# A transformer block kernel: where the feed-forward statistics, one low part and one GpSimd subtraction stand

## The chip, the cores and the metric

The kernel runs on one core of one Trainium2 chip. The metric is the device time of one execution in microseconds (us). Engines are called by the names of the profile: PE is TensorE, DVE is VectorE, ACT is ScalarE, POOL is GpSimd, SP issues most of the transfers.

## What is computed

x holds 128 sequences of 32 tokens with 128 features; cond gives one row of 128 conditions for each sequence. Cut to what matters, the reference is:

```python
ada = (c @ W_ada + b_ada)[:, None, :]
shift1, scale1, gate1, shift2, scale2, gate2 = jnp.split(ada, 6, axis=-1)
h = _layernorm(x) * (1.0 + scale1) + shift1
...
x = x + gate1 * attn_out
h = _layernorm(x) * (1.0 + scale2) + shift2
ff = jax.nn.gelu(h @ W1 + b1, approximate=False) @ W2 + b2
return x + gate2 * ff
```

Left out is softmax attention over each sequence with 16 heads of width 8, and the product with Wo. D_FF is 512. Everything is float32.

## The kernel before

The tokens are cut into NS = 8 tiles of T = 512 tokens (4 groups of 128). Each tile passes the layer norm twice, so there are UNITS = 16 units: unit u < 8 is the first norm of tile u, unit u = 8 + t the second norm (the feed-forward one) of tile t. A unit's norm goes over three engines:

- DVE takes `bn_stats` of the four groups of the tile (L917), four `bn_aggr` (L926) and, outside units 5 to 11, adds eps to the variance (L930). `later_stats(u, t)` does all that for unit u of tile t, after a wait for the tile's attention sum (`x2_ready`); `finish_stats` is its second half.
- POOL raises the variance to -1/2 (`rstd_units`, L280), subtracts the mean (`less_mean`, L314) and multiplies by rstd (`times_rstd`, L320). The last two together are `normalize(u)`.
- PE transposes (`xn_transposes`, L423), DVE multiplies with the scale condition (`scale_h`, L938, units 10 to 15), POOL adds the shift condition (`shift`, L333), ACT rounds to the high part h_hi (`high_of_h`, L807) and POOL subtracts to get the low part h_lo (`low_of_h`, L337).

A product of the feed-forward part is three matmuls: weights' low part by h_hi, high part by h_hi, high part by h_lo. `up(t, c)` (L430, L431, L433) makes column block c = 0 to 3 of the hidden layer of tile t; the first two need h_hi of unit 8 + t, the third needs its h_lo. ACT takes gelu twice from the bank, once into hid_hi (L817) and once into hid (L818); DVE subtracts them into hid_lo (`low_of_hid(t, c)`, L1003); `down(t, c)` (L545, L546, L548) adds block c into the result, and its third matmul (L548) needs hid_lo. When `down(t, 3)` is done, DVE applies the gate (`gate2(t)`, L998), PE transposes back (L559), and DVE adds to x (`add_feed(t)`, L1012). Then SP stores the tile.

Every engine works through a list that is written out by hand and in order; semaphores alone tie the lists together, so a wait at the head of a list holds all that stands behind it. The attention part is `attend(t)` on every engine, the feed-forward part `feed(t)`. In `feed(t)` of DVE stand, in this order: low_of_hid(t, 0), gate2(t-1), low_of_hid(t, 1), (t, 2), add_feed(t-1), low_of_hid(t, 3), scale_h of unit t + 10, and for t below 4 the statistics of unit 12 + t. In `feed(t)` of POOL: shift of unit t + 10, rstd of unit t + 12, low_of_h of unit t + 10, normalize of unit t + 12. PE's `feed(t)`:

```python
for c in range(FC):
    up(t, c)
    if c < 2:
        down(t - 1, c + 2)
    if c == 3:
        branch2_transposes(t - 1)
    if c >= 2:
        down(t, c - 2)
if t < NS - 2:
    xn_transposes(t + 2 + NS)
```

ACT's `feed(t)` is the gelu pairs of c = 0 to 3, with high_of_h of unit t + 9 behind the second pair.

The last gate of the attention part is `gate1(NS - 1)` (L989); its input is the output projection of the last tile (L521).

Of the kernel before, what the change touches and what calls it, by code (L numbers as in the profile page):

```python
# [12 lines left out]
def dit_block(nc, x, cond, W_ada, b_ada, Wq, bq, Wk, bk, Wv, bv, Wo, bo, W1, b1, W2, b2, out):  # L13
# [11 lines left out]
    NS = GROUPS // SB  # L25
# [16 lines left out]
    with ExitStack() as ctx:  # L42
# [101 lines left out]
        def ada(r, t):  # L144
            return adaT[:, r, t * BS:(t + 1) * BS].unsqueeze(2).to_broadcast([D, BS, N])
# [7 lines left out]
        def per_batch(ap):  # L153
            return ap.rearrange("p (b q) -> p b q", q=N)
# [4 lines left out]
        def groups_of(t):  # L159
            return slice(t * SB, (t + 1) * SB)  # L160
# [15 lines left out]
        UNITS = 2 * NS  # L176
# [90 lines left out]
        def _(pool):  # L267
# [15 lines left out]
            def rstd_units(*units):  # L283
                for u in units:
                    c = groups_of(u % NS)
                    if u in EPS_POOL:
                        pool.wait_ge(mv_ready, u + 2)
                        pool.tensor_scalar(var[:, c], mv[:, c, 1], EPS, None, ALU.add).then_inc(pool_var_ready, 1)
                        rstd_of(c, pool_var_ready, u + 1 - EPS_POOL.start)
                    elif u < EPS_POOL.start:  # L290
                        rstd_of(c, var_ready, u + 2)
                    else:
                        rstd_of(c, var_ready, u + 2 - len(EPS_POOL))
# [22 lines left out]
            def times_rstd(u):  # L316
                _, xn3, c = halves_of_xn(u)
                pool.wait_ge(xn_sub, u)
                pool.wait_ge(rstd_ready, u + 2)
                pool.tensor_tensor(xn3, xn3, along_features(rstd[:, c]), ALU.mult).then_inc(xn_ready, 1)  # L320

            def normalize(u):
                less_mean(u)
                times_rstd(u)

            def shift(u):
                h = per_batch(hT[u % 2][:, :])
                if u in COPIED:
                    pool.wait_ge(h_raw, u - 2)
                    pool.tensor_tensor(h, h, ada(SCALE2 if u >= NS else SCALE1, u % NS),  # L330
                                   ALU.mult).then_inc(h_scaled, 1)
                pool.wait_ge(h_scaled, u)
                pool.tensor_tensor(h, h, ada(SHIFT2 if u >= NS else SHIFT1, u % NS), ALU.add).then_inc(h_ready, 1)  # L333

            def low_of_h(u):
                pool.wait_ge(hhi_ready, u - 1)
                pool.tensor_tensor(h_lo[u % 2][:, :], hT[u % 2][:, :], h_hi[u % 2][:, :],  # L337
                                   ALU.subtract).then_inc(hlo_ready, 1)
# [60 lines left out]
            def feed(t):  # L399
                if t == 0:  # L400
                    normalize(NS + 3)
                shift(t + 10)
                if t + 12 < UNITS:
                    rstd_units(t + 12)
                low_of_h(t + 10)
                if t + 12 < UNITS:
                    normalize(t + 12)

            for t in range(NS - 2):
                feed(t)  # L410
# [504 lines left out]
        def _(dve):  # L915
            def group_stats(t, j):
                nc.vector.bn_stats(bn[:, t * SB + j:t * SB + j + 1, :],  # L917
                                   x_sb[:, t * T + j * D:t * T + (j + 1) * D]).then_inc(bn_done, 1)

            def finish_stats(u):  # L920
                c = groups_of(u % NS)
                dve.wait_ge(bn_done, (u + 1) * SB)
                if u >= NS:
                    dve.wait_ge(xn_ready, u - NS)
                for g in range(c.start, c.stop):
                    last = nc.vector.bn_aggr(mv[:, g, :], bn[:, g, :])  # L926
                last.then_inc(mv_ready, 1)
                if u not in EPS_POOL:
                    dve.wait_ge(mv_ready, u + 2)
                    nc.vector.tensor_scalar(var[:, c], mv[:, c, 1], EPS, None, ALU.add).then_inc(var_ready, 1)  # L930

            def scale_h(u):
                dve.wait_ge(xnT_ps, u)
                if u < 4:
                    dve.wait_ge(v_ps, u - 1)
                else:
                    dve.wait_ge(hlo_ready, u - 3)
                nc.vector.tensor_tensor(per_batch(hT[u % 2][:, :]), per_batch(ps_x[:, :]),  # L938
                                        ada(SCALE2 if u >= NS else SCALE1, u % NS), ALU.mult).then_inc(h_scaled, 1)
# [43 lines left out]
            def gate1(t):  # L983
                dve.wait_ge(wo_ps, t + 1)
                if t:
                    dve.wait_ge(zT_ps, t)
                else:
                    dve.wait_ge(ada_ready, 2)
                nc.vector.scalar_tensor_tensor(per_batch(zT[:, :]), per_batch(ps_b[:, :]), obias[:, :],  # L989
                                               ada(GATE1, t), ALU.add, ALU.mult).then_inc(z_ready, 1)  # L990

            def gate2(t):
                dve.wait_ge(w2_ps, t * FC + FC)
                if t:
                    dve.wait_ge(z2T_ps, t)
                else:
                    dve.wait_ge(zT_ps, NS)
                nc.vector.scalar_tensor_tensor(per_batch(zT[:, :]), per_batch(ps_w[t % 2]), biasT[:, F2_B:F2_B + 1],  # L998
                                               ada(GATE2, t), ALU.add, ALU.mult).then_inc(z2_ready, 1)

            def low_of_hid(t, c):
                dve.wait_ge(hid_ready, t * FC + c + 1)
                nc.vector.tensor_tensor(hid_lo[:, c, :], hid[:, c, :], hid_hi[:, c, :],  # L1003
                                        ALU.subtract).then_inc(hid_lo_ready, 1)
# [5 lines left out]
            def add_feed(t):  # L1010
                dve.wait_ge(z2T_ps, t + 1)
                nc.vector.tensor_tensor(tokens(t), ps_b[:, :], tokens(t), ALU.add).then_inc(y_ready, 1)  # L1012
# [133 lines left out]
            def later_stats(u, t):  # L1146
                dve.wait_ge(x2_ready, t + 1)
                for j in range(SB):
                    group_stats(t, j)
                finish_stats(u)  # L1150
# [5 lines left out]
            normalize_heads(PAIRS - 1)  # L1156
            low_of_hid(0, 2)
            low_of_hid(0, 3)
            gate1(NS - 1)
            low_of_hid(1, 0)  # L1160
            add_attention(NS - 1)

            def feed(t):
                if t > 1:
                    low_of_hid(t, 0)
                gate2(t - 1)
                low_of_hid(t, 1)
                low_of_hid(t, 2)
                add_feed(t - 1)
                low_of_hid(t, 3)  # L1170
                if t < NS - 2:
                    scale_h(t + 2 + NS)
                if t < 4:
                    later_stats(UNITS - 4 + t, NS - 4 + t)

            for t in range(1, NS):
                feed(t)
# [35 lines left out]
```

## Time and profile before

| | us |
|---|---|
| median of 3 runs | 159.41 |
| lowest, highest | 157.31, 753.84 |
| the profiled execution's own time | 157.37 |
| its span, first to last instruction | 155.6 |

| engine | busy us | share of the span |
|---|---|---|
| PE | 142.5 | 92% |
| DVE | 135.2 | 87% |
| ACT | 116.5 | 75% |
| POOL | 109.0 | 70% |

The span is what the trace shows; the time of an execution has 1.8 us around it here. Rows of a timeline begin with the start and the duration in us; a duration includes what the instruction was held up after its start. Idle time of the engine before the row stands in brackets with what ended it. A row of busy time by stretch has the stretch, its length, the busy us of PE, PEld (PE's weight loads), DVE, ACT and POOL with their instructions in brackets, the granted clock, the share of the DMA engines, and GB/s.

### The profile page before, as it was taken

How to read it: one execution, taken by the hardware profiler on the slowest of the kernel's cores; microseconds unless marked ns; L12 is line 12 of the kernel's file. 1: busy time of each engine (PE TensorE's matmuls, PEld its weight loads, DVE VectorE, ACT ScalarE, POOL GpSimd, SP SyncE). 2: the span in 40 equal slices, each digit the busy share in tenths (PEclk: the TensorE clock that was granted, in tenths of full speed). 3: DMA queues.
4: the chain of work that ended last, by engine and by line, in shares of the span. 5: the costliest groups of instructions: out<-in, count | busy, mean ns of one | idle time of the engine just before them, and what ended most of it. 6: DMA issues, size and time to landing. Idle time of an engine off the chain costs nothing.

```text
span 155.6 us, 5420 instructions
## 1 busy us (share of the span) xinstructions
PE 142.5 (92%) x2135; PEld 105.4 (68%) x2135; DVE 135.2 (87%) x303; ACT 116.5 (75%) x191; POOL 109.0 (70%) x117
## 2 busy tenths in 40 slices
PE   5977779978999999989999899999989999999992
PEld 4843356755777767777686777676868677888861
DVE  4997997897799899989999999967999999966863
ACT  1889836866877878878888468998697967798950
POOL 8789997546584785837977879965489999837000
PEclk9999999999999999999999999999999999999999
DMA  4960263074544564455445300000012020201213
GB/s 133 283 177 2 60 155 80 0 159 125 99 112 92 91 152 84 82 152 92 86 95 84 86 6 0 0 4 0 9 60 72 0 67 0 67 16 55 67 49 88
DMA packets 13543, 11.83 MB, mean 76 GB/s; under 512 B 1855, under 2 KB 11342, under 8 KB 13518
## 3 DMA queue, kind: packets, MB, share of 16 engines
q1 hardware_dynamic: 12158, 10.24, 28.5%
q10 hardware_dynamic: 1360, 1.25, 2.7%
q8 instruction: 17, 0.28, 0.8%
q14 instruction: 8, 0.07, 0.1%
HBM read 3.35 MB, written 2.10 MB: 35 GB/s over the span
## 4 chain that ended last, share of the span: by engine, by line
PE 64%; DVE 12%; issue 6%; ACT 5%; POOL 4%; ACTq 3%; DMA 2%; SPq 1%; DVEq 0%; POOLq 0%
PE ps_s L475 9%; PE ps_o L503 6%; DVE hid_lo L1003 6%; PE ps_p L489 6%; PE ps_b L521 4%; PE ps_x L489 3%; ACTq L191 3%; PE ps_q L430 2%; PE ps_q L433 2%; PE ps_q L431 2%; PE ps_p L548 2%; PE ps_b L527 2%; PE ps_b L516 2%; PE ps_k L423 2%; PE ps_k L430 2%
## 5 line engine op out<-in xcount | busy, mean ns | idle before, releaser
L1003 DVE TENSOR_TENSOR hid_lo<-hid,hid_hi 128x512 fp32r<-128x512 f32 x32 | 27.6, 871 | 4.0 <-ACT hid L818 3.8
L337 POOL TENSOR_TENSOR h_lo<-hT,h_hi 128x512 fp32r<-128x512 f32 x14 | 18.8, 1344 | 11.8 <-ACT h_hi L807 11.8
L954 DVE TENSOR_REDUCE smax<-ps_s 128x32 f32<-128x1024 f32 x16 | 19.6, 1223 | 3.5 <-PE ps_s L475 3.2
L333 POOL TENSOR_TENSOR hT<-hT,adaT 128x512 f32<-128x512 f32 x15 | 17.2, 1146 | 5.4 <-DVE hT L938 4.9
L961 DVE TENSOR_TENSOR sdif<-ps_s,smax 128x1024 f32<-128x1024 f32 x16 | 19.6, 1222 | 0.5
L280 POOL TENSOR_TENSOR rstd<-var,minus_half 128x4 f32<-128x4 f32 (+1 forms) x17 | 18.4, 1084 | 1.9 <-DVE var L930 0.7
L793 ACT ACTIVATE probT<-ps_p 128x512 f32<-128x512 f32 x19 | 11.4, 598 | 11.1 <-PE ps_p L489 10.9
L475 PE MATMUL ps_s<-kexp,qT 64*32 64x256 f32 x512 | 17.6, 382 | 2.3 <-issue 0.9
L786 ACT ACTIVATE prob<-sdif 128x1024 f32<-128x1024 f32 x16 | 17.0, 1060 | 2.3 <-DVE sdif L961 2.3
L320 POOL TENSOR_TENSOR xn<-xn,rstd 128x512 f32<-128x512 f32 x15 | 17.3, 1156 | 1.1
L314 POOL TENSOR_TENSOR xn<-x_sb,mv 128x512 f32<-128x512 f32 x15 | 17.0, 1135 | 0.0
L330 POOL TENSOR_TENSOR hT<-hT,adaT 128x512 f32<-128x512 f32 x7 | 7.4, 1052 | 12.7 <-ACT hT L772 12.7
L503 PEld LDWEIGHTS ps_o<-vexp,probT 128*32 128x32 f32 x1024 | 10.6, 109 | 6.5 <-issue 4.7
L917 DVE BATCH_NORM_STATS2 bn<-x_sb 128x6 f32<-128x128 f32 x64 | 14.0, 274 | 0.5 <-DMA x_sb<-in_x_dram 0.5
L489 PE MATMUL ps_p<-ident,prob 128*128 128x128 f32 x76 | 12.3, 285 | 1.6 <-ACT probT L793 1.5
L489 PEld LDWEIGHTS ps_p<-ident,prob 128*128 128x128 f32 x76 | 8.0, 140 | 8.4 <-issue 7.8
L503 PE MATMUL ps_o<-vexp,probT 128*32 128x36 f32 x1024 | 12.4, 199 | 0.0
L817 ACT ACTIVATE hid_hi<-ps_s,biasT 128x512 fp32r<-128x512 f32 x16 | 11.0, 689 | 1.6 <-PE ps_s L433 1.3
L475 PEld LDWEIGHTS ps_s<-kexp,qT 64*32 64x32 f32 x512 | 8.4, 106 | 5.6 <-issue 2.8
L807 ACT ACTIVATE h_hi<-hT 128x512 fp32r<-128x512 f32 x14 | 8.8, 629 | 3.9 <-issue 2.1
L818 ACT ACTIVATE hid<-ps_s,biasT 128x512 f32<-128x512 f32 x16 | 11.0, 690 | 0.0
L793 ACT ACTIVATE probT<-ps_x 128x512 f32<-128x512 f32 x13 | 7.8, 600 | 2.9 <-PE ps_x L489 2.9
(179 smaller groups left out, 380.9 us busy)
## 6 DMA issues: line engine op xcount, KB each, us to landing
kexp<-kTm SPq DMA_DIRECT2D x49, 64.0 KB
vexp<-vx SPq DMA_DIRECT2D x32, 72.0 KB, 2.5
x_sb<-in_x_dram SPq DMA_DIRECT2D x7, 256.0 KB, 3.9
out_dram<-x_sb SPq DMA_DIRECT2D x7, 256.0 KB, 2.3
w_sb<-in_L_cond_W_dram SPq DMA_DIRECT2D x2, 256.0 KB, 3.2
kexp<-kTm ACTq DMA_DIRECT2D x7, 64.0 KB
x_sb<-in_x_dram SPq DMA_DIRECT2D x2, 128.0 KB, 2.8
wada_sb<-in_L_cond_W_ada_dram ACTq DMA_DIRECT2D x1, 256.0 KB, 3.8
```

The lines of the kernel that those rows point to most:

```text
L280: pool.tensor_tensor(rstd[:, c], var[:, c], minus_half[:, 0:c.stop - c.start], ALU.pow).then_inc(rstd_ready, 1)
L314: pool.tensor_tensor(xn3, x3, along_features(mv[:, c, 0]), ALU.subtract).then_inc(xn_sub, 1)
L320: pool.tensor_tensor(xn3, xn3, along_features(rstd[:, c]), ALU.mult).then_inc(xn_ready, 1)
L333: pool.tensor_tensor(h, h, ada(SHIFT2 if u >= NS else SHIFT1, u % NS), ALU.add).then_inc(h_ready, 1)
L337: pool.tensor_tensor(h_lo[u % 2][:, :], hT[u % 2][:, :], h_hi[u % 2][:, :], ALU.subtract).then_inc(hlo_ready, 1)
L475: last = nc.tensor.matmul(ps_s[b * N:(b + 1) * N, o:o + HR * N], qT[p][rows, q], kexp[p][rows, :, q], start=True, stop=True)
L489: last = nc.tensor.transpose(bank[:, g * P:(g + 1) * P], prob[n % 2][:, o:o + P], ident[:, :])
L503: last = nc.tensor.matmul(ps_o[b * N:(b + 1) * N, o:o + Q4 * VW], probT[n % 2][:, j, g * P + b * N:g * P + (b + 1) * N], vexp[p][:, :, ((n ...
L793: nc.scalar.activation(probT[n % 2][:, j, :], bank[:, :], ACT.Copy).then_inc(probT_ready, 1)
L954: nc.vector.tensor_reduce(smax[n % 2][:, :], pair_heads(ps_s), axis=AX.X, op=ALU.max).then_inc(max_ready, 1)
L961: nc.vector.tensor_tensor(pair_heads(sdif[n % 2]), pair_heads(ps_s), smax[n % 2][:, :].unsqueeze(2).to_broadcast([P, 2 * H, N]), ALU.subtr ...
L1003: nc.vector.tensor_tensor(hid_lo[:, c, :], hid[:, c, :], hid_hi[:, c, :], ALU.subtract).then_inc(hid_lo_ready, 1)
```

## The change

DVE: the statistics of unit 13 (`later_stats(UNITS - 3, NS - 3)`) go from the end of feed(1) to before the last gate1, those of unit 14 are cut in two halves at the ends of feed(1) and feed(2), those of unit 15 stay at the end of feed(3). In each feed low_of_hid(t + 1, 0) now stands ahead of the statistics, in place of behind them at the start of the next feed. POOL: low_of_h of unit t + 10 now stands ahead of the rstd of unit t + 12.

```diff
@@ -400,10 +400,9 @@
                 if t == 0:
                     normalize(NS + 3)
                 shift(t + 10)
+                low_of_h(t + 10)
                 if t + 12 < UNITS:
                     rstd_units(t + 12)
-                low_of_h(t + 10)
-                if t + 12 < UNITS:
                     normalize(t + 12)
 
             for t in range(NS - 2):
@@ -1156,13 +1155,12 @@
             normalize_heads(PAIRS - 1)
             low_of_hid(0, 2)
             low_of_hid(0, 3)
+            later_stats(UNITS - 3, NS - 3)
             gate1(NS - 1)
             low_of_hid(1, 0)
             add_attention(NS - 1)
 
             def feed(t):
-                if t > 1:
-                    low_of_hid(t, 0)
                 gate2(t - 1)
                 low_of_hid(t, 1)
                 low_of_hid(t, 2)
@@ -1170,8 +1168,18 @@
                 low_of_hid(t, 3)
                 if t < NS - 2:
                     scale_h(t + 2 + NS)
-                if t < 4:
-                    later_stats(UNITS - 4 + t, NS - 4 + t)
+                if t + 1 < NS:
+                    low_of_hid(t + 1, 0)
+                if t == 1:
+                    dve.wait_ge(x2_ready, NS - 1)
+                    group_stats(NS - 2, 0)
+                    group_stats(NS - 2, 1)
+                if t == 2:
+                    group_stats(NS - 2, 2)
+                    group_stats(NS - 2, 3)
+                    finish_stats(UNITS - 2)
+                if t == 3:
+                    later_stats(UNITS - 1, NS - 1)
 
             for t in range(1, NS):
                 feed(t)
```

The changed kernel is one line shorter ahead of these places, so its DVE lines are numbered one lower. On DVE, around the last gate1 (zT<-ps_b) and the first gate2 (zT<-ps_p), there stood before:

```order
L1003 TENSOR_TENSOR hid_lo<-hid,hid_hi 128x512 x2
L989 SCALAR_TENSOR_TENSOR zT<-ps_b,obias,adaT 128x512
L1003 TENSOR_TENSOR hid_lo<-hid,hid_hi 128x512
L1008 TENSOR_TENSOR x_sb<-ps_b,x_sb 128x512
L998 SCALAR_TENSOR_TENSOR zT<-ps_p,biasT,adaT 128x512
```

And at the same place of the changed kernel:

```order
L1002 TENSOR_TENSOR hid_lo<-hid,hid_hi 128x512 x2
L916 BN_STATS bn<-x_sb 128x6 x4
L925 BN_AGGR mv<-bn 128x2 x4
L929 TENSOR_SCALAR var<-mv 128x4
L988 SCALAR_TENSOR_TENSOR zT<-ps_b,obias,adaT 128x512
L1002 TENSOR_TENSOR hid_lo<-hid,hid_hi 128x512
```

The statistics of unit 13 came in ahead of gate1. On DVE, from scale_h in feed(1) (hT<-ps_x) to the gate2 of feed(2) (zT<-ps_o), before:

```order
L938 TENSOR_TENSOR hT<-ps_x,adaT 128x512
L917 BN_STATS bn<-x_sb 128x6 x4
L926 BN_AGGR mv<-bn 128x2 x4
L930 TENSOR_SCALAR var<-mv 128x4
L1003 TENSOR_TENSOR hid_lo<-hid,hid_hi 128x512
L998 SCALAR_TENSOR_TENSOR zT<-ps_o,biasT,adaT 128x512
```

And now, on to the statistics at the end of feed(2):

```order
L937 TENSOR_TENSOR hT<-ps_x,adaT 128x512
L1002 TENSOR_TENSOR hid_lo<-hid,hid_hi 128x512
L916 BN_STATS bn<-x_sb 128x6 x2
L997 SCALAR_TENSOR_TENSOR zT<-ps_o,biasT,adaT 128x512
L1002 TENSOR_TENSOR hid_lo<-hid,hid_hi 128x512 x2
L1011 TENSOR_TENSOR x_sb<-ps_b,x_sb 128x512
L1002 TENSOR_TENSOR hid_lo<-hid,hid_hi 128x512
L937 TENSOR_TENSOR hT<-ps_x,adaT 128x512
L1002 TENSOR_TENSOR hid_lo<-hid,hid_hi 128x512
L916 BN_STATS bn<-x_sb 128x6 x2
L925 BN_AGGR mv<-bn 128x2 x4
L929 TENSOR_SCALAR var<-mv 128x4
```

The low part of block 0 passed the statistics, and what is left between scale_h and gate2 in feed(1) is two `bn_stats`. On POOL, one feed from shift to the next shift, before:

```order
L333 TENSOR_TENSOR hT<-hT,adaT 128x512
L280 TENSOR_TENSOR rstd<-var,minus_half 128x4
L337 TENSOR_TENSOR h_lo<-hT,h_hi 128x512
L314 TENSOR_TENSOR xn<-x_sb,mv 128x512
L320 TENSOR_TENSOR xn<-xn,rstd 128x512
```

And now:

```order
L333 TENSOR_TENSOR hT<-hT,adaT 128x512
L337 TENSOR_TENSOR h_lo<-hT,h_hi 128x512
L280 TENSOR_TENSOR rstd<-var,minus_half 128x4
L314 TENSOR_TENSOR xn<-x_sb,mv 128x512
L320 TENSOR_TENSOR xn<-xn,rstd 128x512
```

h_lo changed places with rstd, and so stands directly behind the shift whose result ACT must round first. PE, ACT and SP keep their lists.

## Rows read from the trace of the kernel before

**Rows 1.** Busy time by stretch, gate2 to gate2: from feed(2), feed(4), feed(5).

```profile
114.81:121.81 7.00, 6.67 (x32) 5.21 (x32) 6.93 (x17) 5.41 (x10) 6.76 (x6) 1.00 0.13 40
...
128.81:134.68 5.87, 5.74 (x29) 4.80 (x30) 5.87 (x9) 4.62 (x9) 5.79 (x5) 1.00 0.16 45
134.68:140.86 6.18, 6.18 (x33) 5.13 (x32) 4.75 (x8) 5.29 (x10) 3.01 (x3) 1.00 0.14 42
```

**Rows 2.** Who waited for whom, 112.9 to 135.7 us: us in total, times, longest.

```profile
POOL hT L333 <- DVE hT L938: 2.4, 1, 2.4
PEld ps_p L548 <- DVE hid_lo L1003: 1.6, 2, 0.8
PEld ps_o L548 <- DVE hid_lo L1003: 0.7, 1, 0.7
POOL rstd L280 <- DVE var L930: 0.7, 3, 0.3
```

**Rows 3.** Timeline of POOL: one feed whole, and the shift of unit 14.

```profile
112.98 1.05 POOL L333 TENSOR_TENSOR hT<-hT,adaT 128x512 f32<-128x512 f32 x1 [2.43 <-DVE hT L938]
114.38 1.39 POOL L280 TENSOR_TENSOR rstd<-var,minus_half 128x4 f32<-128x4 f32 x1 [0.35 <-DVE var L930]
115.75 1.55 POOL L337 TENSOR_TENSOR h_lo<-hT,h_hi 128x512 fp32r<-128x512 f32 x1
117.26 1.50 POOL L314 TENSOR_TENSOR xn<-x_sb,mv 128x512 f32<-128x512 f32 x1
118.83 1.37 POOL L320 TENSOR_TENSOR xn<-xn,rstd 128x512 f32<-128x512 f32 x1
120.16 1.05 POOL L333 TENSOR_TENSOR hT<-hT,adaT 128x512 f32<-128x512 f32 x1
...
134.17 1.49 POOL L333 TENSOR_TENSOR hT<-hT,adaT 128x512 f32<-128x512 f32 x1
```

**Rows 4.** POOL alone, elsewhere: the same operations with no low part of DVE beside them.

```profile
96.01 1.04 POOL L320 TENSOR_TENSOR xn<-xn,rstd 128x512 f32<-128x512 f32 x1
97.33 1.04 POOL L280 TENSOR_TENSOR rstd<-var,minus_half 128x4 f32<-128x4 f32 x1
108.05 1.05 POOL L314 TENSOR_TENSOR xn<-x_sb,mv 128x512 f32<-128x512 f32 x1
```

**Rows 5.** Timeline of DVE in the same feed.

```profile
112.82 0.85 DVE L917 BATCH_NORM_STATS2 bn<-x_sb 128x6 f32<-128x128 f32 x4
114.21 0.69 DVE L1003 TENSOR_TENSOR hid_lo<-hid,hid_hi 128x512 fp32r<-128x512 f32 x1
115.47 2.38 DVE L1003 TENSOR_TENSOR hid_lo<-hid,hid_hi 128x512 fp32r<-128x512 f32 x2
118.37 0.93 DVE L1003 TENSOR_TENSOR hid_lo<-hid,hid_hi 128x512 fp32r<-128x512 f32 x1
```

**Rows 6.** L1003 of DVE, 116 to 117.8 us: durations in ns, min/median/max, and starts.

```profile
L1003 DVE TENSOR_TENSOR hid_lo<-hid,hid_hi x2: 682/1228/1775, 115.5 to 116.1; 128x512 fp32r<-128x512 f32 x2
```

**Rows 7.** Timeline of PE: the first matmuls of feed(5) and feed(6), the third of feed(6).

```profile
131.47 0.48 PE L430 MATMUL ps_k<-h_hi,w_lo 128*128 128x512 f32 x1
...
137.83 0.48 PE L430 MATMUL ps_k<-h_hi,w_lo 128*128 128x512 f32 x1
...
138.37 0.40 PE L433 MATMUL ps_k<-h_lo,w_hi 128*128 128x512 f32 x1
```

**Rows 8.** Timeline of DVE: the last gate1.

```profile
105.55 0.75 DVE L989 SCALAR_TENSOR_TENSOR zT<-ps_b,obias,adaT 128x512 f32<-128x512 f32 x1 [1.90 <-PE ps_b L521]
```

**Rows 9.** Timelines of ACT and POOL: h_hi and h_lo of unit 14.

```profile
135.69 0.64 ACT L807 ACTIVATE h_hi<-hT 128x512 fp32r<-128x512 f32 x1 [0.61 <-POOL hT L333]
136.41 1.29 POOL L337 TENSOR_TENSOR h_lo<-hT,h_hi 128x512 fp32r<-128x512 f32 x1 [0.74 <-ACT h_hi L807]
```

**Rows 10.** Timeline of POOL in feed(0).

```profile
106.81 1.30 POOL L337 TENSOR_TENSOR h_lo<-hT,h_hi 128x512 fp32r<-128x512 f32 x1 [3.01 <-ACT h_hi L807]
...
109.19 1.37 POOL L320 TENSOR_TENSOR xn<-xn,rstd 128x512 f32<-128x512 f32 x1
```

## The prediction

> **What bounds the kernel now.** I read the table of the engines' busy time first (PE 92%, DVE 87%, POOL 70%), which names no bound, then the busy time by stretch for the feed-forward part, which is where the change is made, then the table of waits, and last the timelines of POOL and DVE side by side.
>
> The stretches from gate2 to gate2 show two kinds of feed [rows 1]. From the gate2 of feed(2) to that of feed(3), with statistics between, it is 7.00 us; the two stretches from the gate2 of feed(4) on, without statistics, take 5.87 and 6.18 us. In the long one DVE is busy 6.93 us and POOL 6.76 us of 7.00, PE 6.67. In the last one all of PE's 6.18 us are full while DVE and POOL have room. So the end of the kernel is PE's own pace, and the middle is not: something holds PE there.
>
> The table of waits names DVE: the third matmul of down(t, 0) waits for hid_lo three times, 2.3 us of weight-load idle in all [rows 2]. That is the low part that stands behind the statistics, and it is what the change attacks. But a wait names only the last releaser. DVE's and POOL's timelines show that these two hold each other up. POOL runs from 112.98 to 134.17 us, three periods of shift to shift, 21.19 us or 7.06 each, with almost no idle time [rows 3]. Its operations take 1.39 (rstd), 1.50 (mean) and 1.37 us (multiply) there, and 1.04, 1.05 and 1.04 where no low part of DVE is beside them [rows 3, 4]; h_lo takes 1.55 against 1.29 [rows 3, 9]. From the other side, the low part of block 2, started at 116.07 within POOL's h_lo (115.75 to 117.30), took 1.775 us where its neighbour took 0.682, and ended 0.55 us after POOL's h_lo did [rows 3, 5, 6]. So these two kinds of instruction exclude each other. `bn_stats` does not: four of them, 112.82 to 113.67, ran beside a POOL shift that took its 1.05 us, with nothing longer on either side [rows 3, 5].
>
> POOL's period is therefore a sum: 5.47 us of work alone (shift 1.05, rstd 1.04, h_lo 1.29, mean 1.05, multiply 1.04), 1.39 us pushed in by DVE's four low parts (0.35 + 0.26 + 0.45 + 0.33, each the difference of the two durations above), and 0.23 us waited for var (0.7 us over three times [rows 2]). That makes 7.09, against the 7.06 measured. POOL is full; PE's hold-up of 0.64 us (7.00 less 6.36, where 6.36 is PE's feed(5) without any wait, 131.47 to 137.83 [rows 7]) is slack that DVE could give back, but POOL must feed h_lo to the next up.
>
> **The change part by part.**
>
> Statistics of unit 13 ahead of gate1. They cost 1.39 us (from 112.82, the first `bn_stats`, to 114.21, the low part behind them [rows 5]). DVE idles 1.90 us ahead of gate1, until the output projection [rows 8]. So 1.39 us goes into 1.90 us of idle time and costs nothing; what hides it is PE's way to out_project. Whatever is not covered would land on gate1 one to one, at most 1.39 us if the idle time were gone; I take 0, with 0.5 us to spare. The added wait (for the attention sum of tile 5) is long met. Behind it stand gate1 and the low part (1, 0).
>
> Low part (t+1, 0) ahead of the statistics. It is the same instruction, 1.39 us earlier, and ends before the third matmul of down needs it. This removes PE's hold-up: at most 3 x 0.64 = 1.9 us if nothing else is late.
>
> Statistics of unit 14 in halves. The work is the same, 8 small instructions and one for var; feed(1) has some 0.45 us in place of 1.39, feed(2) some 0.95. gate2(1) can start 0.9 us earlier. DVE is relieved by 1.39 us in all over feeds 1 to 3, since one unit left for idle time.
>
> POOL's swap. This is the part that speaks against the change. h_lo now stands directly behind shift, but must wait for ACT's h_hi between them. The trace shows what that costs when nothing fills it: 0.74 us, at 136.41, where the rstd was absent already [rows 9]. Before, the 1.39 us of rstd covered it. The var wait goes, since var is now early. So the new period is 5.47 + 0.74 plus what DVE pushes in. Four low parts pushed 1.39; if one of them falls into the gap of 0.74, three push 1.05. Bounds: 7.26 and 7.60 us. Against 7.06 that is +0.20 to +0.54 per period, or +0.6 to +1.6 over the three periods from the shift of unit 11 to that of unit 14. Nothing says which, so I take the middle, +0.37 each, +1.1 us. What is gained in return is that h_lo itself comes some 1.2 us earlier behind its own shift (0.74 + 1.29 after it, in place of 1.39 + 0.35 + 1.55) in the feeds of units 11 to 13. For unit 14 nothing is gained, since no rstd stood between there before either.
>
> The start of this chain, 112.98, hangs on DVE's scale_h. In feed(0) h_lo of unit 10 is at 106.81, waiting for h_hi [rows 10]; rstd and normalize of unit 12 now come after it: 108.1 + 3.1 + 0.7 pushed = 111.9, ahead of 112.98. Hidden, but the low part (1, 3) of DVE, just ahead of scale_h, can now meet the end of POOL's multiply: 0 to 0.3 us later, and I take 0.1.
>
> What reaches the end. The shift of unit 14 moves from 134.17 to 135.4; its h_lo was ready at 136.41 + 1.29 = 137.70 and is needed at 138.37 [rows 7, 9], a slack of 0.67 us. From the third matmul of up(6, 0) on PE runs full to its end, so what is late there is late at the end. The sum: 1.1 + 0.1 - 0.67 = +0.5 us. PE, no longer stopped by DVE in feeds 2 to 4, arrives early and waits for h_lo in feeds 5 or 6. The profiled execution took 157.37 us (span 155.6, 1.8 around it), so I forecast 157.9 us. The median of the three runs shown is 159.41 and its lowest 157.31; the profiled execution stands by the lowest, so a median of a few runs can lie up to 2 us above my number for a reason that has nothing to do with the change.
>
> One row of the exclusion needs a second look. The low part of block 1 started at 115.47 while POOL's rstd ran until 115.77, and took 0.682 us, as if nothing were there [rows 3, 6]. The sum above counts nothing for a low part on the tail of an rstd, by that row.
>
> The page "SBUF — State Buffer" of the Trainium skill, section "Who interferes with whom", states a lock: a VectorE instruction with two inputs in SBUF and a GpSimd instruction that reads SBUF keep each other out for the whole instruction, whoever starts first. By that rule the 1.775 us row agrees and the rstd row doesn't; if it held to the end of an rstd here, three low parts would take some 0.25 us more each, and the sum would be 158.6 us.
>
> **The rivals.**
>
> Faster, POOL's gap filled. DVE's low parts all find POOL idle while it waits for h_hi, or ACT's h_hi is so early that the gap is small; then the period stays near 6.6 to 6.9 us and PE's hold-up of 1.9 us comes back in good part. It would be full at 157.37 - 1.9 = 155.5, and I price it at two thirds of that, 156.1 us. For it: DVE has 1.39 us less in these feeds, which is real relief. Against it: with 5.47 + 0.74 a period of 6.9 leaves 0.7 us for four low parts, where before each pushed 0.35.
>
> No change. The gain and the loss cancel, the slack of 0.67 us takes the longer period: 157.4 us. For it: the lower bound of the period, +0.20 each, makes +0.6, within the slack.
>
> Slower. ACT works in order and stands at h_hi until the shift is done; a late shift then holds the gelu of blocks 2 and 3, these hold the low parts, and they hold gate2 and scale_h, so that the next shift is later again. It decides from the point where shift starts more than about 1.3 us later than ACT reaches h_hi. Priced with the upper bound of the period 0.3 at the start, and for the circle 0.2 per feed, a third of the 0.61 us that ACT stood there before [rows 9]: 1.6 + 0.3 + 0.6 - 0.67 = +1.8, 159.2 us. For it: with PE earlier and POOL later, ACT will wait at h_hi longer than that.
>
> Slower, rstd whole. A low part that starts within an rstd is held to its end, like any other: the tail of 0.30 us (115.47 to 115.77) and the 0.55 us after it make 0.85 in place of 0.68, and up to 0.92 where the low part starts a little earlier; some 0.25 us on DVE in each of three feeds: 157.9 + 0.75 = 158.6 us. Against it stands the row above. It is the lock of the Trainium skill's page "SBUF — State Buffer" taken to the letter.
>
> **How the numbers follow.** Forecast (+0.1 to +1.1) 0.40; faster 0.22; no change (within 0.1 either way, or a small gain) 0.18; rstd whole 0.07; slower by the circle 0.13. The likeliest case gives 157.9, its own range 157.5 to 158.5. The range 156.2 to 159.5 takes in most of the faster and of the slower case. 2%, about what a measurement of this kernel can tell from no change, is 3.1 us. No gain can be over the 1.9 us of PE's hold-up, so faster by over 2% gets 0.03; a loss of 3.1 us needs the circle at twice its price: 0.06.
>
> **What would show it.** Right: between shift and h_lo on POOL a wait of about 0.7 us for ACT's h_hi in each feed; shift to shift 7.25 to 7.6 us; no wait of down's third matmul for hid_lo in feeds 2 to 4; instead PE waits for h_lo or h_hi at the start of feed(5) or feed(6), and the shift of unit 14 starts at 135 to 136 us. Also, gate1 still at 105.5 us. Wrong: shift to shift at 6.8 us or less (then it is faster), gate1 late by more than 0.1 us, or var late for rstd of unit 14 or 15.

## The result, and the profile after

The changed kernel took 158.78 us (median of 6 runs), the kernel before 159.91 us in its 6 runs. Those hold disturbed ones (156.72 to 753.84), so the medians mislead and the comparison is the ratio without them: 1.0112, 95% interval 1.0066 to 1.0157. That is slower by 1.1%, which is inside 2% but clear of zero. The prediction had 157.9 us, +0.5 us on the profiled 157.37. Two later measurements of the same code gave 0.9987 (0.9957 to 1.0017) and 1.0026 (0.9997 to 1.0054). So the first question is which part of the 1.1% is the change.

The profiled execution took 158.90 us with a span of 157.1, 1.5 us more than before. Busy time from the start of the last gate1 to the end of the last addition to x, first before, then after (the columns are those of [rows 1]):

```profile
105.55:153.26 47.71, 45.56 (x221) 35.74 (x219) 42.24 (x80) 36.53 (x60) 29.60 (x22) 1.00 0.13 39
```

```profile
106.49:154.73 48.24, 45.41 (x221) 35.79 (x219) 38.51 (x71) 35.56 (x60) 30.14 (x23) 1.00 0.13 39
```

I call this stretch the stage. It grew by 0.53 us. The other 0.94 us stand ahead of gate1, where no list differs but for the statistics of unit 13, and those did not delay it. Timeline of DVE after:

```profile
104.49 0.86 DVE L916 BATCH_NORM_STATS2 bn<-x_sb 128x6 f32<-128x128 f32 x4
105.39 0.38 DVE L925 BATCH_NORM_AGGREGATE mv<-bn 128x2 f32<-128x6 f32 x4
105.80 0.17 DVE L929 TENSOR_SCALAR var<-mv 128x4 f32<-128x4 f32 x1
106.49 0.75 DVE L988 SCALAR_TENSOR_TENSOR zT<-ps_b,obias,adaT 128x512 f32<-128x512 f32 x1 [0.52 <-PE ps_b L520]
```

The 1.90 us of idle time of [rows 8] are 0.52 now, and PE still ends them. What came in far ahead of that is one pause of PE in the middle of a group of value matmuls, in the first attention feeds (timeline of PE):

```profile
26.67 0.32 PE L502 MATMUL ps_o<-vexp,probT 128*32 128x36 f32 x10 [1.69 <-issue]
```

"Issue" means that PE waited for nothing that the profile shows as a semaphore. With the ten of this row the group has its 64 matmuls, so no record is missing in the pause.

POOL after, which answers to [rows 3] and [rows 9]:

```profile
113.85 1.43 POOL L333 TENSOR_TENSOR hT<-hT,adaT 128x512 f32<-128x512 f32 x1 [1.23 <-DVE hT L937]
116.02 1.28 POOL L337 TENSOR_TENSOR h_lo<-hT,h_hi 128x512 fp32r<-128x512 f32 x1 [0.74 <-ACT h_hi L806]
117.26 1.47 POOL L280 TENSOR_TENSOR rstd<-var,minus_half 128x4 f32<-128x4 f32 x1
118.71 1.25 POOL L314 TENSOR_TENSOR xn<-x_sb,mv 128x512 f32<-128x512 f32 x1
120.03 1.48 POOL L320 TENSOR_TENSOR xn<-xn,rstd 128x512 f32<-128x512 f32 x1
121.48 1.06 POOL L333 TENSOR_TENSOR hT<-hT,adaT 128x512 f32<-128x512 f32 x1
...
128.64 1.04 POOL L333 TENSOR_TENSOR hT<-hT,adaT 128x512 f32<-128x512 f32 x1
...
136.17 1.49 POOL L333 TENSOR_TENSOR hT<-hT,adaT 128x512 f32<-128x512 f32 x1
```

Shift to shift is 7.63, 7.16 and 7.53 us, 22.32 in all, where it was 21.19. The wait of 0.74 us for h_hi is in each. The chain of work that ended last runs over POOL and ACT alone from 113.85 to 139.69 us, where before it ran over DVE from 107.98 to 128.90. A part of it after:

```profile
128.68 1.02 POOL hT L333
129.72 0.64 ACT h_hi L806
130.43 1.69 POOL h_lo L337
132.11 1.43 POOL rstd L280
```

And PE and DVE:

```profile
139.73 0.50 PE L432 MATMUL ps_k<-h_lo,w_hi 128*128 128x512 f32 x1 [0.56 <-POOL h_lo L337]
```

```profile
129.01 0.70 DVE L929 TENSOR_SCALAR var<-mv 128x4 f32<-128x4 f32 x1
129.63 0.74 DVE L997 SCALAR_TENSOR_TENSOR zT<-ps_o,biasT,adaT 128x512 f32<-128x512 f32 x1
130.29 0.67 DVE L1002 TENSOR_TENSOR hid_lo<-hid,hid_hi 128x512 fp32r<-128x512 f32 x1
```

PE waits for h_lo in up(6, 0), where it did not before. The DVE rows are new: var of unit 15 took 0.70 us where it takes 0.17, because POOL's shift ran from 128.64 to 129.68, and gate2 stood behind it. The low part behind gate2 then began 0.14 us ahead of POOL's h_lo (130.43), which took 1.69 us in place of 1.29.

### The profile page after: what moved, and what is told of

Read it like the earlier page. It is cut to its first block, busy times and chain, and to the rows that moved or that the text cites. A ratio compares the mean times of both kernels' runs of the same rounds, so it can differ in the third digit from the quotient of the medians.

```text
span 157.1 us, 5420 instructions
## 1 busy us (share of the span) xinstructions
PE 143.3 (91%) x2135; PEld 105.9 (67%) x2135; DVE 132.7 (84%) x303; ACT 115.8 (74%) x191; POOL 108.1 (69%) x117
## 4 chain that ended last, share of the span: by engine, by line
PE 56%; POOL 19%; ACT 8%; issue 6%; DVE 5%; ACTq 3%; DMA 2%; POOLq 0%
PE ps_s L474 9%; PE ps_o L502 7%; PE ps_p L488 6%; PE ps_b L520 4%; POOL hT L333 4%; POOL rstd L280 4%; POOL h_lo L337 4%; POOL xn L320 3%; PE ps_x L488 3%; POOL xn L314 3%; ACTq L191 3%; PE ps_q L429 2%; PE ps_q L432 2%; PE ps_q L430 2%; PE ps_b L526 2%
## 5 line engine op out<-in xcount | busy, mean ns | idle before, releaser
L1002 DVE TENSOR_TENSOR hid_lo<-hid,hid_hi 128x512 fp32r<-128x512 f32 x32 | 24.8, 776 | 8.5 <-ACT hid L817 8.3
L474 PE MATMUL ps_s<-kexp,qT 64*32 64x256 f32 x512 | 18.3, 382 | 2.3 <-issue 0.8
L314 POOL TENSOR_TENSOR xn<-x_sb,mv 128x512 f32<-128x512 f32 x15 | 16.4, 1094 | 0.0
```

What stands on the lines that cost most here:

```text
L314: pool.tensor_tensor(xn3, x3, along_features(mv[:, c, 0]), ALU.subtract).then_inc(xn_sub, 1)
L474: last = nc.tensor.matmul(ps_s[b * N:(b + 1) * N, o:o + HR * N], qT[p][rows, q], kexp[p][rows, :, q], start=True, stop=True)
```

## The experiments

All are ratios to the kernel before, measured beside it. "Stage" is the length of the stretch above in the profiled execution, "periods" are POOL's shift to shift from unit 11 to 14, all in us.

| kernel | ratio (95%) | stage | periods |
|---|---|---|---|
| before | | 47.71 | 7.18, 7.00, 7.01 |
| before_again | 1.0007 (0.997, 1.0044) | 48.14 | 7.18, 7.00, 7.00 |
| after | 1.0112 (1.0066, 1.0157) | 48.24 | 7.63, 7.16, 7.53 |
| after_again | 0.9987 (0.9957, 1.0017) | 48.24 | 7.65, 7.16, 7.53 |
| after_third | 1.0026 (0.9997, 1.0054) | 48.24 | 7.64, 7.14, 7.53 |
| pool_swap | 0.9978 (0.9942, 1.0015) | 47.81 | 6.93, 6.94, 6.93 |
| after_low_back | 0.9974 (0.9934, 1.0014) | 47.84 | 6.93, 6.94, 6.93 |
| low_first_only | 0.9985 (0.9951, 1.0019) | 47.92 | 7.19, 7.25, 7.25 |
| stats13_only | 1.0027 (0.9984, 1.007) | 47.95 | 6.98, 7.01, 6.99 |
| dve_only | 0.9925 (0.9891, 0.9959) | 46.90 | 6.54, 6.87, 7.25 |
| pool_ahead | 0.9916 (0.9878, 0.9954) | 46.31 | 6.44, 6.32, 6.87 |
| before_light | 0.9912 (0.9874, 0.9949) | 46.47 | 6.75, 6.75, 6.75 |
| after_light | 1.0067 (1.0021, 1.0113) | 48.53 | 6.82, 7.34, 7.78 |
| dve_only_light | 0.9926 (0.9893, 0.9959) | 46.90 | 6.82, 7.44, 6.76 |

**The same two kernels again.** after_again and after_third are the changed kernel, before_again the kernel before, unchanged.

> The changed kernel once more. Its profiled execution began the last gate1 at 106.49 us, before at 105.55, though no list differs ahead of it; PE stood 1.69 us there within one group of value matmuls. Theory 1, chance of one execution: the stall is absent or elsewhere, gate1 starts at 105.0 to 105.9, the span is 156.2 +- 0.3 and the ratio to before about 1.004. Theory 2, the shifted code itself: the stall stands at the same place again, gate1 at 106.3 or later, ratio 1.009 or more. Both: from gate1 to the end of the last x_sb addition 48.2 us against 47.7 before.

> The kernel before once more, as a null: ratio 1.000 within 0.004. Theory 1 (chance) expects that gate1 starts anywhere from 105.0 to 106.5 in such profiles; theory 2 (code) expects 105.5 again. From gate1 to the end of the last x_sb addition 47.7 us, POOL's shift to shift 7.0 to 7.2 us.

> The changed kernel a third time, since the first measurement gave 1.0112 and the second 0.9987. From gate1 to the last addition it must be 48.2 us again (48.24 both times), against 47.7 or 48.1 before, which is +0.1 to +0.5 us. If the 0.9 us ahead of gate1 came by chance of its executions, the ratio is 0.999 to 1.004; if it belongs to the code, 1.007 or more.

The stage is 48.24 us in all three executions of the changed kernel, so that part is fixed. What lies ahead of it is not: gate1 began at 106.49, 105.27 and 104.62 us, and the pause at 26.67 us was gone in both repeats. A pause of the same kind stood at the same place in the profiles of stats13_only (1.68 us) and after_light (1.90), and another of 0.97 to 1.15 us, ended at 86 to 88 us, in after_again, stats13_only and before_light; no kernel here has another order than the others ahead of 100 us. One thing goes with the first pause. In these three profiles the DMA queue that the page calls "q8 instruction" moved its first block since 10 us at 24.2 to 24.5 us, 0.6 to 0.9 us ahead of the pause; in the other eleven profiles, without this pause, that block came at 18 to 19 or 22 to 23 us. That points to program code that arrived late, in some executions and not in others of the same kernel; it is a coincidence in time and not shown to be the cause. So the 0.94 us of the first profile did not come back with the changed kernel, and the second and third ratios say the same of the times. Whether the first ratio of 1.0112 came from this alone stays open: it rests on 6 runs a side, the others on 12 and 35.

before_again showed something else. Its stage is 0.43 us longer than that of the first profile, in the same code. Timelines of DVE and POOL, first of before, then of before_again:

```profile
140.11 0.69 DVE L1003 TENSOR_TENSOR hid_lo<-hid,hid_hi 128x512 fp32r<-128x512 f32 x1
...
140.12 1.59 POOL L333 TENSOR_TENSOR hT<-hT,adaT 128x512 f32<-128x512 f32 x1 [2.43 <-DVE hT L938]
```

```profile
139.70 1.59 DVE L1003 TENSOR_TENSOR hid_lo<-hid,hid_hi 128x512 fp32r<-128x512 f32 x1
...
139.68 1.05 POOL L333 TENSOR_TENSOR hT<-hT,adaT 128x512 f32<-128x512 f32 x1 [2.43 <-DVE hT L938]
```

A low part of DVE and a shift of POOL begin within 0.02 us of each other, and whichever is first keeps the other out. When POOL wins, the low part takes 1.59 us in place of 0.69, and gate2 waits behind it. Up to there the two executions are alike: the shift of unit 14 starts 28.62 and 28.61 us after gate1. stats13_only has the same near tie (POOL 141.60, DVE 141.62) and the same 1.59 us. Against the two profiles of before the change costs 0.53 or 0.10 us of stage.

**POOL's swap alone.**

```diff
-                if t + 12 < UNITS:
-                    rstd_units(t + 12)
                 low_of_h(t + 10)
                 if t + 12 < UNITS:
+                    rstd_units(t + 12)
                     normalize(t + 12)
```

> The kernel before with POOL's swap alone (h_lo ahead of rstd). Theory: the swap alone lengthens POOL's period, shift to shift 7.2 to 7.6 us, with a wait of 0.74 us for h_hi in each feed; since DVE holds PE as before, the end of the kernel moves by 0 to +0.6 us. Rival (the loss belongs to DVE's part, the swap is harmless or a gain, since h_lo comes earlier behind its shift): period at or below 7.1, end -0.5 to 0 us.

The wait of 0.74 us is in every feed, and yet the period fell to 6.93 us. That is the rival's outcome for the period, and it refutes my account of the swap. The profiled execution of this run had a granted clock of 0.97 from 30 to 80 us and began gate1 late, at 107.30; from 104 us on the clock was 1.00, and its periods are the same as those of after_low_back. Timeline of POOL in pool_swap:

```profile
114.64 1.05 POOL L333 TENSOR_TENSOR hT<-hT,adaT 128x512 f32<-128x512 f32 x1 [1.23 <-DVE hT L937]
116.44 1.29 POOL L337 TENSOR_TENSOR h_lo<-hT,h_hi 128x512 fp32r<-128x512 f32 x1 [0.74 <-ACT h_hi L806]
117.68 1.46 POOL L280 TENSOR_TENSOR rstd<-var,minus_half 128x4 f32<-128x4 f32 x1
119.12 1.04 POOL L314 TENSOR_TENSOR xn<-x_sb,mv 128x512 f32<-128x512 f32 x1
120.24 1.37 POOL L320 TENSOR_TENSOR xn<-xn,rstd 128x512 f32<-128x512 f32 x1
```

And of DVE:

```profile
115.86 0.69 DVE L1002 TENSOR_TENSOR hid_lo<-hid,hid_hi 128x512 fp32r<-128x512 f32 x1
116.47 0.74 DVE L997 SCALAR_TENSOR_TENSOR zT<-ps_o,biasT,adaT 128x512 f32<-128x512 f32 x1
117.13 1.74 DVE L1002 TENSOR_TENSOR hid_lo<-hid,hid_hi 128x512 fp32r<-128x512 f32 x2
```

The low part of block 0, behind the statistics, ran from 115.86 to 116.55 in POOL's wait, which ended at 116.44, and h_lo took its 1.29 us all the same. The four low parts lengthen only two of POOL's operations: rstd (+0.42) and multiply (+0.33). 5.47 + 0.74 + 0.75 = 6.96, against the 6.93 measured.

**DVE's part alone** is the changed kernel with POOL's order of before (the diff above, reversed, on the changed kernel).

> The changed kernel with POOL's order of before: DVE's three moves alone. Theory: rstd covers the wait for h_hi again, the period falls to 6.8 to 6.9 us since no var is waited for, PE's hold-up goes in part, and gate1 to the end is 0.6 to 1.2 us shorter than before (46.5 to 47.1 us). Rival (DVE's moves bring the loss): gate1 to the end 48.0 us or more, shift to shift over 7.1.

It is faster than before, 0.9925, and by 0.8 us of stage against the first profile of before (1.2 against the second), in the middle of what was expected. So DVE's three moves are a gain that POOL's swap takes away. The period was wrong in detail: 6.54, 6.87 and 7.25, not an even 6.8.

**The low part back in place.**

```diff
@@ the changed kernel, DVE, feed(t)
+                if t > 1:
+                    low_of_hid(t, 0)
                 gate2(t - 1)
...
-                if t + 1 < NS:
-                    low_of_hid(t + 1, 0)
```

> The changed kernel with low part (t, 0) back at the start of its feed, behind the statistics; POOL's swap and the moved and halved statistics stay. If the loss of the full change needs swap and early low part together (early low part and var meet h_lo or shift on POOL, and gate2 waits behind them), this is 47.4 to 47.9 us from gate1 to the last addition and the period 6.9 to 7.1 us. If the swap alone makes POOL's period long, as predicted (7.26 to 7.60 us), it stays at 48.2 or above.

47.84 and 6.93: without the early low part the loss is gone, as it is without the swap (dve_only). Each alone leaves the stage between the two profiles of before (pool_swap 47.81, low_first_only 47.92); both, with the moved statistics, make 48.24. Whether the two suffice without the moved statistics was not tried.

The stage hides a part of this, as it holds what happens at 140 us: in pool_swap and after_low_back, as in before_again, POOL's shift began first there and the low part took 1.45 and 1.42 us. The start of the shift of unit 14 after that of gate1 lies ahead of it: 28.61 and 28.62 us before, 28.14 in pool_swap, 28.13 in after_low_back, 29.11 in low_first_only, 28.08 in dve_only, 29.66 to 29.69 in the changed kernel. By that measure the swap alone gains 0.48 us, the early low part alone loses 0.49 (and has it back at the end, with 47.92 us of stage), and the changed kernel loses 1.06. Only the changed kernel and the one before have more than one profile; theirs agree in this measure within 0.03 us.

**The early low part alone**, on the kernel before:

```diff
-                if t > 1:
-                    low_of_hid(t, 0)
                 gate2(t - 1)
...
+                if t + 1 < NS:
+                    low_of_hid(t + 1, 0)
                 if t < 4:
                     later_stats(UNITS - 4 + t, NS - 4 + t)
```

> The kernel before with only low part (t+1, 0) ahead of the statistics of each feed. By the prediction's account this alone ends PE's hold-up, but POOL stays full: shift to shift 7.0 to 7.2 us, gate1 to the last addition 47.6 to 48.3 us, no gain. Rival, the hold-up of PE was the bound: 46.8 us or less.

As expected, no gain: 0.9985. POOL's period is 7.19 to 7.25, and PE's wait for hid_lo has only changed its name. From the table of waits, 112.5 to 135.3 us:

```profile
PEld ps_b L559 <- DVE zT L998: 2.7, 3, 1.1
PE ps_b L559 <- DVE zT L998: 1.5, 3, 0.7
```

The transposes behind gate2 are late now, as gate2 still stands behind the statistics.

**The statistics of unit 13 alone**, on the kernel before:

```diff
             low_of_hid(0, 3)
+            later_stats(UNITS - 3, NS - 3)
             gate1(NS - 1)
...
-                if t < 4:
+                if 1 < t < 4:
                     later_stats(UNITS - 4 + t, NS - 4 + t)
```

> The kernel before with the statistics of unit 13 ahead of gate1 and nothing else. Both theories: gate1 is not delayed (idle before it about 0.5 us), scale_h to gate2(1) is 1.4 us shorter. Theory (POOL full from the shift of unit 11 on): only the first var wait and one period shorten, gate1 to the last addition 0 to 0.5 us less than before (47.2 to 47.9). Rival (this move is the whole gain of the DVE part): 0.8 us less or more.

Its stage is 47.95, the ratio 1.0027 with an interval that holds 1. The gain of dve_only is thus not in one of these two moves. Whether the halves are what joins them was not tried.

**Lighter POOL.** In three kernels less_mean and times_rstd of units 12 to 15 work on one column in place of 128; they leave out most of the second norm of tiles 4 to 7.

```diff
+                if u > 11:
+                    pool.tensor_tensor(xn3[:, :, 0:1], x3[:, :, 0:1], mv[:, c, 0:1], ALU.subtract).then_inc(xn_sub, 1)
+                    return
...
+                if u > 11:
+                    xn3 = xn3[:, :, 0:1]
+                    pool.tensor_tensor(xn3, xn3, rstd[:, c].unsqueeze(2), ALU.mult).then_inc(xn_ready, 1)
+                    return
```

> The kernel before with POOL's normalize of units 12 to 15 cut to one column of 128 per group (it leaves out most of the second norm of tiles 4 to 7), which takes about 2 us of 5.5 off each of POOL's periods. Theory 1, POOL is full and sets the pace of feeds 2 to 4: shift to shift falls from 7.0 to about 6.4 to 6.7, gate1 to the last addition from 47.7 - 48.1 to 46.3 - 46.9 us. Theory 2, the chain over scale_h, ACT and the low parts sets it, and POOL's fullness follows from that: under 0.5 us gained.

> The changed kernel with the same cut. Theory 1: with POOL no longer full its wait for h_hi costs nothing and PE's own pace is left, shift to shift 6.4 us, gate1 to the last addition 45.6 to 46.3 us, below before_light. Theory 2: low part (t+1, 0) now waits for ACT's hid ahead of the statistics and gate2, and the lock holds var behind h_lo; then nothing or little is gained, 47.5 us or more, above before_light.

> after_light (48.5 us from gate1 to the last addition) with POOL's order of before; leaves out the same part of the second norm. If h_lo directly behind shift is what catches var (1.17 and 1.21 us in place of 0.17 in after_light) and so holds gate2, var is back at 0.17 us and the stage takes 46.9 to 47.5 us. If the early low part alone is to blame, it stays at 48 or more. Both: not below before_light (46.5), as the early low part stands ahead of gate2 waiting for ACT.

On the kernel before this is worth 1.2 to 1.7 us of stage, as theory 1 had it: 46.47. The changed kernel does not gain: 48.53 after 48.24, ratio 1.0067, as theory 2 had it. POOL is busy 20.75 us of the stage there, in place of 30.14, and still the stage is the longest of all. So to take work off POOL does not help the changed kernel, although its own chain ran over POOL: another chain, as long, takes over. Timelines of POOL and DVE in after_light:

```profile
130.60 1.28 POOL L344 TENSOR_TENSOR h_lo<-hT,h_hi 128x512 fp32r<-128x512 f32 x1 [1.69 <-ACT h_hi L813]
```

```profile
128.66 0.80 DVE L1009 TENSOR_TENSOR hid_lo<-hid,hid_hi 128x512 fp32r<-128x512 f32 x1 [0.88 <-ACT hid L824]
...
130.69 1.21 DVE L936 TENSOR_SCALAR var<-mv 128x4 f32<-128x4 f32 x1
131.82 0.74 DVE L1004 SCALAR_TENSOR_TENSOR zT<-ps_o,biasT,adaT 128x512 f32<-128x512 f32 x1
```

The early low part waits 0.88 us for ACT, at the head of DVE's list; the statistics behind it then end just as POOL's h_lo begins. var, started 0.09 us after h_lo, takes 1.21 us, and gate2 is late by the 1.04 us more. The chain of work that ended last goes through it; the 1.09 us of "issue" are var held:

```profile
129.38 0.87 DVE bn L923 x4
130.28 0.39 DVE mv L932 x4
130.73 1.09 issue
131.82 0.75 DVE zT L1004
132.62 0.66 PE ps_b L565 x4
```

With POOL's order of before (dve_only_light) the stage is 46.90, 1.6 us less, and var is back at 0.17. That is the 46.90 us of dve_only again: with DVE's moves in, the lighter POOL gains nothing there either.

**A version that beats both.** pool_ahead takes dve_only and moves more into idle time. Against dve_only:

```diff
@@ POOL, feed(t)
                 shift(t + 10)
-                if t + 12 < UNITS:
-                    rstd_units(t + 12)
+                if t == 0:
+                    rstd_units(12, 13)
+                if t == 3:
+                    rstd_units(15)
                 low_of_h(t + 10)
-                if t + 12 < UNITS:
-                    normalize(t + 12)
+                if t == 0:
+                    normalize(12)
+                    normalize(13)
+                if t == 1:
+                    rstd_units(14)
+                if t == 2:
+                    normalize(14)
+                if t == 3:
+                    normalize(15)
@@ DVE
             low_of_hid(1, 0)
+            dve.wait_ge(x2_ready, NS - 1)
+            group_stats(NS - 2, 0)
+            group_stats(NS - 2, 1)
             add_attention(NS - 1)
...
                 if t == 1:
-                    dve.wait_ge(x2_ready, NS - 1)
-                    group_stats(NS - 2, 0)
-                    group_stats(NS - 2, 1)
-                if t == 2:
                     group_stats(NS - 2, 2)
                     group_stats(NS - 2, 3)
                     finish_stats(UNITS - 2)
+                if t == 2:
+                    dve.wait_ge(x2_ready, NS)
+                    group_stats(NS - 1, 0)
+                    group_stats(NS - 1, 1)
                 if t == 3:
-                    later_stats(UNITS - 1, NS - 1)
+                    group_stats(NS - 1, 2)
+                    group_stats(NS - 1, 3)
+                    finish_stats(UNITS - 1)
```

> A version to beat both: DVE's moves, and one step further (two bn_stats of unit 14 in the 0.5 us of idle time ahead of the last attention addition, the others in feed(1), those of unit 15 in halves in feeds 2 and 3), and POOL's rstd of unit 13 in its 3 us of idle time ahead of h_lo of unit 10, its normalize in the idle time ahead of the shift of unit 11. Theory: POOL has 3 us less to do from the shift of unit 11 on, gate1 to the last addition 46.1 to 46.7 us, against 46.9 of the DVE moves alone and 47.7 - 48.1 before; ratio 0.988 to 0.992. Rival: more low parts meet POOL between 108 and 113 us and scale_h of unit 11 comes late: 47 us or more.

The stage is 46.31, 1.4 to 1.8 us below before and 0.6 below dve_only; the ratio, 0.9916, cannot be told from that of dve_only. Timeline of POOL:

```profile
105.45 1.01 POOL L280 TENSOR_TENSOR rstd<-var,minus_half 128x4 f32<-128x4 f32 x1 [1.36 <-DVE var L939]
107.14 1.29 POOL L337 TENSOR_TENSOR h_lo<-hT,h_hi 128x512 fp32r<-128x512 f32 x1 [0.68 <-ACT h_hi L816]
...
111.06 1.28 POOL L314 TENSOR_TENSOR xn<-x_sb,mv 128x512 f32<-128x512 f32 x1 [0.17 <-PE ps_x L432]
112.41 1.37 POOL L320 TENSOR_TENSOR xn<-xn,rstd 128x512 f32<-128x512 f32 x1
113.74 1.49 POOL L333 TENSOR_TENSOR hT<-hT,adaT 128x512 f32<-128x512 f32 x1
```

The idle times of 3.01 and 2.43 us of [rows 3, 10] now hold the rstd and the normalize of unit 13, and the shift of unit 11 follows without a wait.

## Why the prediction was right or wrong

- **The time.** 157.9 us was forecast and 158.78 measured, inside 156.2 to 159.5; but the forecast was +0.3%, and the first measurement +1.1%. Two steps failed. For the size it is the frame of the sum: it took all that lies ahead of the last gate1 as fixed, at +0. In the profiled execution 0.94 us of the 1.5 stood there. For the mechanism it is POOL's swap, below. For the stage the term was +0.5 and +0.53 was measured against the profile that the prediction had: +1.13 for the periods, -0.07 at the shift of unit 11 (7.36 us after gate1, 7.43 before; +0.1 was forecast), and 0.53 taken off behind the shift of unit 14 (0.67 was forecast). Against before_again the stage is only 0.10 us longer; that 0.43 us hang on a near tie I had not seen in the trace.
- **Statistics of unit 13** at no cost: right. gate1 still waited 0.52 us for PE.
- **PE's hold-up** of down's third matmul goes: right, and alone, in low_first_only, it was worth nothing.
- **The period** of 7.26 to 7.60 us: 7.63, 7.16, 7.53, in sum 1.13 us more against 1.1 forecast. PE waits for h_lo in up(6, 0).
- **"POOL's swap ... is the part that speaks against the change"**, through an uncovered wait of 0.74 us: this step was wrong. The wait is there, but with the low part in its old place it is a gap in which DVE's low part runs free, and the period is 6.93. The sum assumed one or no low part in the gap and the others pushing as before; in truth the early low part leaves the gap. In the first period it meets the shift instead (1.43 us in place of 1.05 at 113.85). What DVE pushes in (shift, h_lo, rstd, mean, multiply, in this order) is 0.38 + 0 + 0.43 + 0.20 + 0.44 = 1.45 in the first period, 0.97 in the second, where neither shift nor h_lo is pushed, and 1.35 in the third, 0.40 of it on h_lo; in pool_swap it is 0.75. So the number came out by luck: the swap alone, which I had charged with it, shortens the period, and the loss came only with the early low part beside it.
- **No loss through var**: not in the prediction, which said that var comes early. In the period before the shift of unit 14 it was held by POOL for 0.5 us, with gate2 and the low part behind it that pushed h_lo. That this hold alone makes the 0.40 us of h_lo is argued from these rows; no run takes it away by itself.
- **Rstd whole**, the rival from the lock: it did not come. In pool_swap the low part that began at 117.13 took 1.14 us, to 118.27, 0.54 us past the end of h_lo (116.44 + 1.29); the next one, wholly inside rstd's 117.68 to 119.14, took 0.68 us. An rstd does not hold a low part that starts in it. Here these traces differ from the lock that the prediction took from the Trainium skill's page "SBUF — State Buffer", section "Who interferes with whom", and the measurement decides.
- **The circle over ACT** did not come, and its condition was not met. ACT stood 0.42, 1.30, 1.88 and 2.10 us ahead of h_hi of units 11 to 14, but the shift's own duration is in that: the shift began at most 0.80 us after ACT reached h_hi (unit 13: 127.84 and 128.64), where I had asked for 1.3.

The page "SBUF — State Buffer" of the Trainium skill, section "Who interferes with whom", also counts `tensor_scalar` among the instructions that can take the shared ports. The traces agree: var, a tensor_scalar of 4 elements a row, took 0.17 us alone, 0.70 beside a shift and 1.21 beside h_lo.

## What to carry to other kernels

Where two engines exclude each other, a wait on one is room for the other: before filling or opening a gap, write down which instruction of the other engine now runs in it and where that one goes. Judge moves that touch the same pair of engines together: here a swap that shortened POOL's period lengthened it once a low part had moved as well, and moves that gained nothing alone (stats13_only, low_first_only) stand in a set of three that gains 0.75%. And look at the stretch that a change touches apart from what lies ahead of it: the stage was the same within 0.01 us in three executions, while its start moved by 1.9.

## What was not expected of the hardware

- A tiny instruction can wait as long as a big one: var of 0.17 us took 1.21 because it started 0.09 us behind a POOL subtraction. It stood ahead of gate2.
- Which of two instructions starts first, within 0.02 us, went with 0.43 us of the stage between two executions of the same code.
- PE paused 1.0 to 1.9 us in the middle of a group of like matmuls, in some executions and not in others of the same kernel. The pauses of 1.68 to 1.90 us went with a block on the "instruction" DMA queue that came at 24.2 to 24.5 us, in three profiles of three, and not at 18 or 22 us as in the other eleven.
